# Which engine folds the expert results in attention 1: GpSimd for seven of eight tiles, or VectorE for all

## The diff under test

VectorE now folds every tile, directly before its own combine. GpSimd's five folds in the pipeline and two ahead of it are gone. The function `fold` is as before; the semaphores are the same.

```diff
 # at_dve, end of a step
                 t2 = ahead(L, t, 3)
                 if t2 is not None:
+                    fold(t2, eng=nc.vector)
                     combine(t2)
 # at_pool, within a step, between ln2_rstd and fill_c / the softmax scaling
-                t2 = ahead(L, t, 4)
-                if t2 is not None and t2 > 2:
-                    fold(t2)
 # before_at_dve, layer 1
                 q_low(L, 1)
+                fold(1, eng=nc.vector)
                 combine(1)
                 ln2_stats(1)
 # before_at_pool, layer 1
                 k_low(L, 0)
                 ln2_rstd(0)
-                fold(1)
-                fold(2)
```

## What the kernel has to compute

```python
x = x + _L0_xattn_ref(_layernorm(x), ctx, ...)
x = x + _L0_ffn_ref(_layernorm(x), ...)   # top 6 of 28 experts; y = sum of 6 weighted results per token
x = x + _L1_xattn_ref(_layernorm(x), ctx, ...)   # 16 heads of 128; q and k RMS-normalised, softmax, @ Wo
x = x + _L1_ffn_ref(_layernorm(x), ...)
```

## Where the time went without the edit

| what | us |
|---|---|
| median of 3 runs (lowest to highest) | 938.28 (937.49 to 939.97) |
| profiled execution's own time | 947.95 |
| its span | 945.4 |
| TensorE busy (matmuls) | 834.5 (88%) |
| VectorE busy | 601.0 (64%) |
| ScalarE busy | 578.9 (61%) |
| GpSimd busy | 542.0 (57%) |

### One profiled run, no edit

The page is one execution under the profiler, slowest core; times in us unless marked ns, Lnnn a source line. Parts: engine busy times, 40 slices in busy tenths (PEclk is TensorE's granted clock), DMA queues, the critical chain, the costliest instruction groups (busy, mean ns, idle before and its releaser), DMA issues.

```text
span 945.4 us, 16401 instructions
## 1 busy us (share of the span) xinstructions
PE 834.5 (88%) x4830; PEld 696.5 (74%) x4830; DVE 601.0 (64%) x1333; ACT 578.9 (61%) x1462; POOL 542.0 (57%) x578
## 2 busy tenths in 40 slices
PE   3799999999726988889879858999999997999997
PEld 3679999998624666666556647888888986788886
DVE  6867777777374444243424466888888764677765
ACT  4888888887224444244424458888888861655552
POOL 4776666766102667567647457667676656355530
PEclk9999999999955999799989969999999998999999
DMA  9230000000012445455540131111001001011001
GB/s 310 74 109 7 2 7 8 7 7 7 6 38 57 161 149 182 158 182 186 198 161 10 35 100 34 35 34 34 2 2 67 1 1 46 22 59 42 33 0 44
DMA packets 33488, 61.88 MB, mean 65 GB/s; under 512 B 7398, under 2 KB 22780, under 8 KB 33408
## 3 DMA queue, kind: packets, MB, share of 16 engines
q1 hardware_dynamic: 26208, 47.61, 15.2%
q0 software_dynamic: 7200, 13.31, 4.3%
HBM read 84.93 MB, written 12.04 MB: 103 GB/s over the span
## 4 chain that ended last, share of the span: by engine, by line
PE 63%; DVE 12%; POOL 7%; issue 7%; ACT 5%; DMA 4%; SPq 2%; DVEq 0%; POOLq 0%; ACTq 0%
PE ps L246 12%; PE ps L248 11%; PE ps L247 11%; PE ps L1067 8%; PE ps L1084 6%; PE ps L515 4%; POOL small_sb L786 3%; PE ps L1075 2%; PE ps L565 2%; DMA F_sb<-w 2%; PE ps L529 2%; PE ps L524 1%; PE ps L1057 1%; SPq L911 1%; ACT F_sb L620 1%
## 5 line engine op out<-in xcount | busy, mean ns | idle before, releaser
L246 PE MATMUL ps<-R_sb 128*128 128x256 f32 (+1 forms) x808 | 289.4, 358 | 24.1 <-DVE R_sb L726 5.0
L247 PE MATMUL ps<-R_sb 128*128 128x256 f32 (+1 forms) x808 | 276.0, 342 | 0.0
L248 PE MATMUL ps<-R_sb 128*128 128x256 f32 (+1 forms) x808 | 275.9, 341 | 0.0
L246 PEld LDWEIGHTS ps<-R_sb 128*128 128x128 f32 x808 | 157.3, 195 | 41.0 <-issue 14.1
L248 PEld LDWEIGHTS ps<-R_sb 128*128 128x128 f32 x808 | 157.1, 194 | 17.2
L247 PEld LDWEIGHTS ps<-R_sb 128*128 128x128 f32 x808 | 158.0, 196 | 11.2
L786 POOL TENSOR_TENSOR small_sb<-small_sb 128x8 f32<-128x8 f32 x64 | 105.3, 1645 | 78.5 <-DVE small_sb L703 78.3
L620 ACT ACTIVATE F_sb<-ps,small_sb 128x128 f32<-128x128 f32 x256 | 114.4, 464 | 32.4 <-POOL small_sb L780 31.2
L1067 PE MATMUL ps<-F_sb 128*128 (+1 forms) x300 | 110.5, 494 | 10.0 <-DMA F_sb<-w 10.0
L920 POOL DMA_INDIRECT F_sb<-xs,x_row_sb x75 | 77.1, 1027 | 65.8 <-DVE y_row_sb L1269 32.0
L930 POOL DMA_INDIRECT yt<-F_sb,y_row_sb x75 | 76.0, 1014 | 53.9 <-DVE small_sb L1290 25.7
(11 more groups left out here) (218 smaller groups left out, 1655.2 us busy)
## 6 DMA issues: line engine op xcount, KB each, us to landing
F_sb<-w SPq DMA_DIRECT2D x75, 608.0 KB
F_sb<-w SPq DMA_DIRECT2D x8, 770.0 KB, 4.3
F_sb<-yt SPq DMA_DIRECT2D x8, 768.0 KB, 4.5
F_sb<-wo SPq DMA_DIRECT2D x4, 1024.0 KB, 8.8
F_sb<-wvT SPq DMA_DIRECT2D x4, 512.0 KB, 6.6
F_sb<-wq SPq DMA_DIRECT2D x4, 512.0 KB, 8.6
F_sb<-wq SPq DMA_DIRECT2D x2, 1024.0 KB, 7.2
F_sb<-xs,x_row_sb POOLq DMA_INDIRECT x75, 3.0
```

Of the source, the lines that this page charges most:

```text
L246: nc.tensor.matmul(out, lH, rH, start=start, stop=False, skip_group_check=True)
L247: nc.tensor.matmul(out, lH, rL, start=False, stop=False, skip_group_check=True)
L248: return nc.tensor.matmul(out, lL, rH, start=False, stop=stop, skip_group_check=True)
```

## On the chip

Change in run time: +0.59%.

The kernel became slower. Medians of 14 runs each: 945.49 us with the change (941.66 to 951.38), 938.03 us before (933.92 to 943.8). The ratio of the two kernels is 1.0059 with a 95% interval of 1.0034 to 1.0083; on 938.28 us that is 5.5 us, between 3.2 and 7.8 us. The two medians by themselves lie 7.5 us apart, within that interval.

What follows compares the result with a forecast made beforehand. The prediction took TensorE to set the pace in attention 1, idling where it waits for VectorE. It summed 1.8 us (tiles 4 to 7), 0.96 (tile 1) and 0.2 (tile 2) to about 3.0 us, so 941.2 us, range 938.0 to 943.8 us.

Steps and rivals of the forecast that it cites:

- TensorE sets the pace in the steady part: Attention 1, steady part: TensorE busy 26.49 of 27.30 us over four units with a fold, idle at most 0.8 us per tile.
- Without GpSimd's fold VectorE's second low part comes 0.5 us earlier: Steady step of attention 1: removing GpSimd's 1.83 us fold lets VectorE's work of that step end 0.5 us earlier, no more.
- All of those 0.5 us reach TensorE: Tiles 4 to 7: the 0.5 us gained on VectorE counts in full at line 353, for which TensorE waits.
- The fold adds 0.96 us to the path: VectorE's fold, between the low parts and line 353, takes 0.96 us on the path TensorE waits for.
- the forecast's net 0.45 us per tile: Line 353 in tiles 4 to 7: fold added against earlier low parts, about +0.45 us each, +1.8 us for four tiles.
- The fold of tile 1 goes into the starting chain in full, 0.96 us: Start of attention 1: VectorE's combine of tile 1 leads to TensorE's 2.71 us wait; the fold adds its full 0.96 us.
- Tile 2 costs 0.2 us: Tile 2, in attention 1: an allowance of +0.2 us for VectorE's fold.
- Tile 3 costs nothing: Tile 3, in attention 1: TensorE never idles there, so VectorE's fold adds nothing.
- The forecast's way to a faster kernel: Tiles 4 to 7: exponentials gain 0.68 us, line 948 is freed of some 0.7 us; 937.7 us; chance of faster 0.08.

## Looking back

### Why the prediction was right in its direction and short in its size

The main cause: VectorE's fold stands between the softmax's low parts (a low part is a tensor less its rounded copy) and the combine (the three additions to `x`), on the chain that ends in the normalised row for which TensorE waits in the next step. With the change TensorE waits 1.28 us for that row in each of tiles 4 to 7, before it 0.43 us: 3.4 of the 6.25 us that attention 1 grew in the traces. The rest is 1.0 us up to tile 1's norm, 1.3 us in tile 2 and 0.5 us in tile 3. With the fold of tiles 3 to 7 alone on VectorE these waits were the same, 1.28 to 1.30 us (ratio to the kernel before 1.0047, 1.0018 to 1.0077). The same fold, on VectorE in the same step but ahead of its wait for the exponentials, left a wait of 0.30 us (ratio 0.9993, 0.9962 to 1.0024), as much as with no fold at all. So what costs there is not VectorE's busy time as such, but the fold's place in its order, and with it the operations of GpSimd that it and its followers meet.

The prediction forecast 3.0 us more, 941.2 us; the ratio makes it 5.5 us, about 943.8 us, the upper end of its range, 938.0 to 943.8 us, and the median alone, 945.49 us, lies above it. That the kernel would be slower was given a chance of 0.46, as much as a time within 0.3%. Step by step:

- TensorE sets the pace in the steady part and idles there only where it waits for VectorE's normalised rows: right. Its busy time over the four tiles 4 to 7 is the same in both kernels (105.91 and 105.92 us); what grew is the wait.
- Without GpSimd's fold VectorE's second low part comes 0.5 us earlier: right on VectorE. From the start of the maximum of the scores to the start of that low part it took 4.62 us before (641.19 to 645.81 in the trace) and 4.17 us after (631.87 to 636.04).
- All of those 0.5 us reach TensorE: so it was in the kernel after, but by luck of timing. From that low part to TensorE's transpose it took 3.01 us before and 4.31 us after; 1.30 us more, less 0.45 us, is the 0.85 us by which the wait grew. Yet with no fold of tiles 3 to 7 on any engine the wait fell only from 0.44 to 0.30 us. There VectorE's first addition and its normalisation met GpSimd's multiplications and lasted 0.73 and 1.14 us for 0.42 and 0.40, while the last addition was let off (0.43 us for 1.15). So GpSimd's fold was hardly on the path by itself.
- The fold adds 0.96 us to the path: mis-sized by the collision. It lasted 1.26 us beside GpSimd's scaling of k. So the forecast's net 0.45 us per tile became 1.26 - 0.45 = 0.8 us, measured 0.85, and 1.8 us became 3.4 us. With a fold by a reduction that reads one tensor (part of the sum is left out), 1.03 us long beside the same GpSimd operations, the wait was 1.08 us.
- The fold of tile 1 goes into the starting chain in full, 0.96 us: the chain was right, and TensorE's wait there grew from 2.71 to 3.69 us, but the size came out by luck. Beside a GpSimd operation the fold lasted 2.03 us; the first addition behind it, which had met that operation before, shrank from 1.51 to 0.42 us, and 0.94 us was left.
- Tile 2 costs 0.2 us: wrong. The stretch between the norms of tiles 1 and 2 took 24.8 us in the three kernels in which VectorE folds tile 2, and 21.5 to 23.5 us in the five in which GpSimd does, so the cost is 1.3 to 3.4 us; the granted clock there differs too (means of 0.81 to 0.94 in the five, the longest times at 0.81, and 0.90 to 0.91 in the three), and no run narrows it. The fold itself took 0.95 us, but it pushed two additions beside GpSimd's work (1.26 and 1.37 us for 0.42 each), and the maxima of the scores and the exponentials came late behind them. With the low part of the weights Wq, for which TensorE had waited 2.17 us, put ahead of the fold, the stretch stayed at 24.83 us.
- Tile 3 costs nothing, since TensorE never idles there: wrong, 0.5 us, and TensorE did idle, 0.38 us at tile 3's norm before the change and 0.93 us with it. The fold there kept 0.95 us, but the addition behind it took 1.15 us for 0.42. With the reduction of one input, 1.03 us long, that addition kept 0.42 us and the wait was 0.38 us again. How the delay travels from the addition to the norm was not followed.
- The forecast's way to a faster kernel, that VectorE's last addition would no longer be held up in tiles 4 to 7, did not come: it took 1.15 us before and after.

The Trainium skill bears on this: SBUF — State Buffer, Who interferes with whom, says that a VectorE instruction with two SBUF inputs contends with a GpSimd instruction that reads SBUF, and that `tensor_reduce` on this chip never does. The traces agree: the fold of two inputs took 1.26 us beside GpSimd's scaling of k and 0.95 us apart from it, and the reduction 1.03 us beside it, near 1.0 us, an estimate from a reduction of 512 elements that took 0.68 us.

### What to carry to other kernels

An operation that is twice as fast on another engine (here 0.96 us for 1.83 us) can still cost time: what counts is whose order it stands in, and in front of what. Before moving it, look in the timeline for the place in the new engine's step where that engine waits for another, and put it there; the same fold cost 0.98 us per tile (a wait of 1.28 us against 0.30 us) directly before the combine, and nothing when it began 1.8 us earlier in the step (the ratio to the kernel before was then 0.9993, 0.9962 to 1.0024, so nothing was gained either). And where VectorE and GpSimd work side by side on tensors in SBUF, cost an added operation by its stretched duration, and ask what it pushes the following ones into.

### What the runs showed of the hardware that was not expected

- The delay by collision is large for short operations, and it moves: VectorE's additions of 128x256 took 0.42 us alone and 0.73 to 1.51 us when they met a GpSimd operation of 128x512, and which one of the three additions it was changed from kernel to kernel. It goes both ways: GpSimd's operation on 128x1 took 1.26 us for 0.55 beside VectorE's fold. In tile 3, where the fold began 0.04 us ahead of GpSimd's scaling of the probabilities, the fold kept 0.95 us and the scaling took 1.80 us for 1.04.
- VectorE's normalisation (line 353), with one tensor in SBUF and pointers to scalars, took 1.14 us for 0.40 beside GpSimd's scaling of the probabilities, so reading one tensor is no protection by itself, although the reduction, which also reads one, kept its time.
- Not every GpSimd operation collides: where the fold stood ahead of VectorE's wait for the exponentials, it kept 0.94 to 0.95 us in all of tiles 3 to 7, though it began 0.5 us into GpSimd's power operation on 128x8, which kept its 1.64 to 1.65 us, and ended before it. The Trainium skill (SBUF — State Buffer, SBUF: two separate sides) says that whichever of the two starts first holds the shared ports for its whole instruction; here the later one was not held up, and the measurement decides.
